# A recurrent gate kernel: keeping the last column of the traces on ScalarE instead of VectorE

**Profiler page.** The page is one execution under the profiler, slowest core; times in us unless marked ns, Lnnn a source line. Parts: engine busy times, 40 slices in busy tenths (PEclk is TensorE's granted clock), DMA queues, the critical chain, the costliest instruction groups (busy, mean ns, idle before and its releaser), DMA issues.

```text
span 539.4 us, 7941 instructions
## 1 busy us (share of the span) xinstructions
PE 521.9 (97%) x2834; PEld 452.9 (84%) x2834; DVE 458.3 (85%) x740; ACT 277.3 (51%) x521; POOL 35.8 (7%) x77
## 2 busy tenths in 40 slices
PE   8999689999999999999889999999999999999996
PEld 7898568898788988899668998889988898889875
DVE  6799999889967999649995899948997689989994
ACT  6868465641747346552374625654255632773252
POOL 0000003400002000110000100020000200002002
PEclk9999989999999999999999999999999999999998
DMA  7625302313003140061400404013120311005012
GB/s 246 241 80 158 70 9 78 119 41 86 33 0 117 40 117 0 11 186 41 117 1 0 142 17 117 1 70 86 32 85 0 118 41 40 0 2 156 2 39 80
DMA packets 32640, 37.93 MB, mean 70 GB/s; under 512 B 2770, under 2 KB 19666, under 8 KB 32610
## 3 DMA queue, kind: packets, MB, share of 16 engines
q1 hardware_dynamic: 32178, 37.14, 23.2%
q10 hardware_dynamic: 432, 0.41, 0.3%
HBM read 20.73 MB, written 8.42 MB: 54 GB/s over the span
## 4 chain that ended last, share of the span: by engine, by line
PE 58%; DVE 28%; ACT 6%; issue 3%; DMA 3%; POOL 1%; SPq 0%; DVEq 0%; POOLq 0%; ACTq 0%
PE psB L353 9%; PE psB L355 9%; PE psB L354 9%; DVE tr L1241 7%; PE psA L353 6%; PE psA L355 6%; PE psA L354 6%; PE psA L561 4%; PE psA L558 4%; PE psA L557 4%; DVE tr L1062 3%; DVE cts L1065 3%; DVE th L1062 3%; DVE tr L1169 2%; DMA xraw<-in_x_t 1%
## 5 line engine op out<-in xcount | busy, mean ns | idle before, releaser
L1241 DVE TENSOR_TENSOR_SCAN tr<-decay,tr_last,tr 128x512 f32<-128x512 f32 x64 | 78.5, 1269 | 0.0
L759 ACT ACTIVATE th<-th,half_b 128x512 f32<-128x512 f32 x32 | 23.1, 723 | 75.8 <-DVE th L1062 47.8
L353 PE MATMUL psA<-cts,wtemp 128*128 128x512 f32 x112 | 45.3, 404 | 9.9 <-DVE cts L1065 5.2
L1062 DVE SCALAR_TENSOR_TENSOR tr<-th,blend,mod 128x512 f32<-128x512 f32 x64 | 45.3, 749 | 1.3
L1065 DVE TENSOR_TENSOR cts<-tr,cts 128x512 fp32r<-128x512 f32 (+1 forms) x72 | 42.7, 594 | 4.2 <-ACT cts L736 2.0
L814 ACT ACTIVATE cts<-tr 128x512 fp32r<-128x512 f32 x32 | 21.5, 671 | 46.6 <-DVE tr L1250 46.6
L353 PE MATMUL psB<-xs_sgs,wl 128*128 128x512 f32 x116 | 45.2, 390 | 0.0
L354 PE MATMUL psB<-xs_sgs,wl 128*128 128x512 f32 x116 | 45.2, 390 | 0.0
L355 PE MATMUL psB<-xs_sgs,wl 128*128 128x512 f32 x116 | 45.1, 389 | 0.0
L354 PE MATMUL psA<-cts,wtemp 128*128 128x512 f32 x112 | 44.5, 397 | 0.0
L355 PE MATMUL psA<-cts,wtemp 128*128 128x512 f32 x112 | 44.3, 396 | 0.0
(11 more groups left out here) (243 smaller groups left out, 1449.4 us busy)
## 6 DMA issues: line engine op xcount, KB each, us to landing
out<-res SPq DMA_DIRECT2D x31, 256.0 KB, 2.2
xraw<-in_x_t SPq DMA_DIRECT2D x7, 1024.0 KB, 5.5
res<-normed SPq DMA_DIRECT2D x56, 128.0 KB, 2.7
mod<-mod_rows SPq DMA_DIRECT2D x8, 512.0 KB, 3.7
res<-in_w_g SPq DMA_DIRECT2D x4, 256.0 KB, 4.8
res<-in_w_temp SPq DMA_DIRECT2D x4, 256.0 KB, 3.4
xraw<-in_w_out SPq DMA_DIRECT2D x4, 256.0 KB, 3.3
xraw<-in_w_subj SPq DMA_DIRECT2D x1, 1024.0 KB, 5.5
```

The source lines that it names most:

```text
L353: pe.matmul(dst, w[HI], a[HI], start=start, stop=False)
L759: act.activation(th[:, o % 2], th[:, o % 2], ACT.Tanh, bias=half_b[:, V_BG + o:V_BG + o + 1], scale=0.5)\
L1062: return dve.scalar_tensor_tensor(out=dst, in0=a, scalar=s, in1=b, op0=op0, op1=op1)
L1241: dve.tensor_tensor_scan(buf, decay[:, 1 + d:2 + d].to_broadcast([P, N]), buf, tr_last[:, d, c:c + 1], ALU.mult, ALU.add).then_inc(trace, 1)
```

**Old kernel.**

| what | value |
|---|---|
| time, median of 3 runs (lowest to highest) | 541.02 us (540.62 to 541.08) |
| the profiled execution: its own time, its span | 541.45 us, 539.4 us |
| busy: TensorE, VectorE, ScalarE, GpSimd | 521.9, 458.3, 277.3, 35.8 us |
| chain that ended last, by engine | PE 58%, DVE 28%, ACT 6%, issue 3%, DMA 3%, POOL 1% |
| scans of the traces (L1241) | x64, 78.5 us busy, 1269 ns each |
| copies into `tr_last` (L1245) | x64, 144 ns each (median) |
| tiles whose scans of the traces lie in the chain | 0 (from 49.31 us), 1 (115.72), 3 (247.77), 7 (493.80) |

**Computes.**

```python
x = x + (einsum('bnh,boh->bno', x, W[subject_id]) + b[:, None, :])     # a weight chosen by subject; call it y
ctx = causal_ema(y, tau_ctx)                                           # h = alpha * h + y, along time
wg = sigmoid(einsum('btc,ec->bte', concatenate([y, ctx]), Wg) + bg)
gated = y * wg
mod = 0.5 + sigmoid(gelu(y @ Wn1.T + bn1) @ Wn2.T + bn2)               # two modulators, one for each trace
traces = [causal_ema(gated * mod[..., d, None], tau[d]) for d in (0, 1)]
temporal = sum(traces[d] * softmax(blend, axis=0)[d] for d in (0, 1))
gate = sigmoid(temporal @ Wtemp.T + btemp)
soma = gelu(y @ Wsoma.T + bsoma)
out = layernorm((soma * gate) @ Wout.T) * gamma + beta
return y + out                                                         # x is (2, 2048, 512), float32
```

**Patch.** In chunks 0, 1 and 2 of a tile ScalarE copies the last columns, each copy after the scan that it reads, and counts them in a semaphore of its own, `tr_kept`. VectorE's sum of such a chunk waits for ScalarE's two copies. In chunk 3 VectorE keeps them as before. ScalarE's new work stands at set places in its program, and in tile 0 the four splits of the output weight are put in other places around it.

```diff
--- before.py
+++ after.py
@@ -169,7 +169,7 @@
         soma_done = sem("soma_done")
         g_th, gated = sem("g_th"), sem("gated")
         q_mm, q_kept, g_sum = sem("q_mm"), sem("q_kept"), sem("g_sum")
-        trace = sem("trace")
+        trace, tr_kept = sem("trace"), sem("tr_kept")
         blended, bl_hi, bl_lo = sem("blended"), sem("bl_hi"), sem("bl_lo")
         t_th, sg_raw, sg_hi, sg_lo = sem("t_th"), sem("sg_raw"), sem("sg_hi"), sem("sg_lo")
         last_half, last_scaled, last_squared = (sem(f"last_{n}") for n in ("half", "scaled", "squared"))
@@ -228,6 +228,8 @@
                         for t in (soma, y)]
 
         last_halves = [(psA[:, KT - 1, :E // 2], slice(0, E // 2)), (psB[:, LAST_BANK[0], E // 2:], slice(E // 2, E))]
+
+        TRACE_STEPS = KT * 2 * D + D
 
         def tr_slot(c):
 
@@ -813,20 +815,28 @@
                     need(act, g_mm, n * KT + KT)
                 act.activation(apart(cts[:, tr_slot(c), HI]), timed(tr0[:, c % 2]), ACT.Copy).then_inc(bl_hi, 1)
 
+            def keep_traces(n, c):
+                for d, buf in enumerate((tr0[:, c % 2], tr1[:])):
+                    need(act, trace, n * TRACE_STEPS + c * 2 * D + D + d + 1)
+                    act.activation(tr_last[:, d, c:c + 1], buf[:, N - 1:N], ACT.Copy).then_inc(tr_kept, 1)
+
             def first_gates():
 
                 keep(0, 2)
                 gate(0, 0)
                 keep(0, 3)
                 split_out_weight(0)
-                split_out_weight(1)
+                keep_traces(0, 0)
                 gate(0, 1)
                 split_blend(0, 0)
+                split_out_weight(1)
                 split_out_weight(2)
+                gate(0, 2)
                 split_out_weight(3)
-                gate(0, 2)
+                keep_traces(0, 1)
                 split_blend(0, 1)
                 gate(0, 3)
+                keep_traces(0, 2)
                 split_blend(0, 2)
 
             def gates(n, b_next):
@@ -834,12 +844,15 @@
                 gate(n, 0)
                 keep(n, 1)
                 keep(n, 2)
+                keep_traces(n, 0)
                 gate(n, 1)
                 split_blend(n, 0)
                 keep(n, 3)
                 gate(n, 2)
+                keep_traces(n, 1)
                 split_blend(n, 1)
                 gate(n, 3)
+                keep_traces(n, 2)
                 split_blend(n, 2)
                 make_y(n + 1, b_next)
                 split_blend(n, KT - 1)
@@ -1212,15 +1228,14 @@
                                   rows_j.rearrange("p k (t b) -> p b k t", b=P // QP)).then_inc(turned, 1)
 
             def traces(n, first=False, last=False):
-                STEPS = 6
-                need(dve, trace, n * KT * STEPS)
+                need(dve, trace, n * TRACE_STEPS)
                 need(dve, blended, n * KT)
                 need(dve, ctx_lo, n * KT + KT)
                 if not first:
                     add_ctx(n, 0)
                 for c in range(KT):
                     s = c % 2
-                    base = n * KT * STEPS + c * STEPS
+                    base = n * TRACE_STEPS + c * 2 * D
                     need(dve, g_th, n * KT + c + 1)
                     if c >= 1:
                         need(dve, blended, n * KT + c)
@@ -1240,13 +1255,15 @@
                         dve.wait_ge(trace, base + d + 1)
                         dve.tensor_tensor_scan(buf, decay[:, 1 + d:2 + d].to_broadcast([P, N]), buf,
                                                tr_last[:, d, c:c + 1], ALU.mult, ALU.add).then_inc(trace, 1)
-                    for d, buf in enumerate((tr0[:, s], tr1[:])):
-                        dve.wait_ge(trace, base + D + d + 1)
-                        dve.tensor_copy(tr_last[:, d, c:c + 1], buf[:, N - 1:N]).then_inc(trace, 1)
-
+                    if c == KT - 1:
+                        for d, buf in enumerate((tr0[:, s], tr1[:])):
+                            dve.wait_ge(trace, base + D + d + 1)
+                            dve.tensor_copy(tr_last[:, d, c:c + 1], buf[:, N - 1:N]).then_inc(trace, 1)
                     if c == 0:
                         add_ctx(n, 1)
-                    dve.wait_ge(trace, base + D + D + 1)
+                    dve.wait_ge(trace, base + D + D + (1 if c == KT - 1 else 0))
+                    if c < KT - 1:
+                        dve.wait_ge(tr_kept, n * (KT - 1) * D + (c + 1) * D)
                     dve.tensor_tensor(tr0[:, s], tr0[:, s], tr1[:], ALU.add).then_inc(blended, 1)
                     if first and c == 0:
                         turn(n, 0, y)
@@ -1366,7 +1383,7 @@
                 if sequence_end:
                     dve.wait_ge(ctx_kept, TPB * KT)
                     link(dve.memset(ctx_last[:], 0.0))
-                    dve.wait_ge(trace, TPB * KT * 6)
+                    dve.wait_ge(trace, TPB * TRACE_STEPS)
                     link(dve.memset(tr_last[:], 0.0))
                 gate_soma_and_scan(n)
                 if boundary:
```

**After the run.** About level: a run takes 0.15% more time than it did.

| | before | after |
|---|---|---|
| time, median of 22 runs (lowest to highest) | 541.01 us (540.62 to 542.19) | 541.84 us (541.47 to 543.16) |
| ratio, 95% interval | | 1.0015 (1.0009 to 1.002) |
| the profiled execution: its own time, its span | 541.45, 539.4 us | 542.01, 540.0 us |

The kernel became 0.83 us slower. The interval leaves no doubt that it is slower, and the change is within 0.2%.

What follows compares the result with a forecast made beforehand. VectorE was taken to set the pace in tiles 0, 1, 3 and 7, TensorE in the others. Chunk 0's gain, chunks 1 and 2's loss and tile 0's extra gave -1.1 + 0.8 + 0.5 = +0.2 us: 541.3 us, range 540.3 to 542.5.

Steps and rivals of the forecast that it cites:

- no change beyond 0.2%: Whole kernel: time within 0.2% of before, chance 0.74; slower 0.19, faster by over 0.2% 0.07.
- Which tiles count: VectorE sets the pace in tiles 0, 1, 3 and 7; in the other four TensorE does, change worth nothing.
- The wait of chunks 1 and 2: Sum waits for ScalarE's copy and two hand-offs, starting 0.23 us after the scans, not 0.13: eight losses, 0.8 us.
- The prediction's way to 543.2 us: If ScalarE's one-column copy costs 0.37 us, eight sums each lose 0.32 us and tile 0's sum 1.05: about 2.2 us.
- The gain of chunk 0: Chunk 0: two copies leave VectorE, nothing next needs them; 0.27 us gained in each of four tiles, 1.1 us.
- Tile 0: Chunk 1: output weight split ahead of ScalarE's copies; sum 3.2 us after scans began, not 2.58, 0.5 us extra loss.

**Why the prediction was right.**

Forecast were 541.3 us, 540.3 to 542.5, and no change beyond 0.2%; measured were 541.84 us and +0.15%. The mechanism was right: a gain in chunk 0, a loss in chunks 1 and 2, an extra loss in tile 0. Two terms of the sum were mis-sized and a third was missing. That the change stayed within 0.2% was in part luck: the terms that the prediction had come, as measured, to 1.4 us, or 0.26%, and only the missing term brought it below 0.2%.

**Main cause.** In chunks 1 and 2 VectorE's sum of the two traces waits for a round trip over ScalarE: it started 0.34 us after the scans instead of 0.10, in tile 0 once 0.71. That cost 2.3 us; chunk 0 gave back 0.9 us and the end of the kernel about 0.6. With that wait taken away and the copies kept on ScalarE (they then read a constant, and the state carried from tile to tile is left out), the kernel took 539.38 us instead of 541.84. ScalarE's added work by itself costs nothing that shows.

**Which tiles count: right.** The prediction held that only tiles 0, 1, 3 and 7 set the end, since in the others TensorE does. In these four tiles the delays of chunks 1 and 2 add up to 2.3 us, in all eight to 3.7 us, and moving these two chunks back to VectorE measured 2.26 us.

**The wait of chunks 1 and 2: mis-sized.** The prediction priced the delay of one sum at 0.10 us, 0.8 us for eight. It was 0.24 us, 1.9 us for eight. The parts: ScalarE's copy of one column took 0.20 us and not the estimated 0.15 (between 0.06 and 0.2, an upper end that none of the prediction's rows shows); the hand-back from ScalarE took 0.11 us and not 0.04; and the old sum followed 0.10 to 0.11 us after the scans, where the prediction took 0.13 from tile 4, which runs in a loop. The hand-back was long because, in the tiles that are written out, the wait for ScalarE was an instruction of its own ahead of the sum, and the sum started 0.07 us behind it. With the sum's other wait, for its own scans, dropped, the sum itself waits for ScalarE; it came 0.27 us after the scans instead of 0.34, and the kernel took 541.11 us. The prediction's way to 543.2 us, a copy of one column at 0.37 us, did not come, since the copy took 0.20.

"ScalarE: Activation LUTs" of the Trainium skill, What ACT_TABLE_LOAD costs, gives an ACTIVATE with immediate scale and bias as 186 ns plus 0.833 ns for a column, which makes 187 ns here, an estimate from that page. The trace agrees within a tenth: 185 to 204 ns, median 203.

**The gain of chunk 0: a little too large.** Forecast were 0.27 us for each of four tiles, 1.1 us. The next add came 0.19 us earlier and the sum of chunk 0 0.21 to 0.23 us, 0.9 us together: the two copies of before began 0.08 us ahead of the scans' end and ended 0.08 us behind the next start, so their 0.27 us of duration was not the time that they took from the engine.

**Tile 0: right.** The prediction said that a split of the output weight on ScalarE would hold up the copies of chunk 1 and delay the sum by 0.6 us; it was 0.62. With the split moved behind the copies the sum came 0.34 us after the scans instead of 0.71, and the median was 541.54 us.

**The end of the kernel: missing.** By the terms above the change costs 1.4 us, and 0.83 was measured. Before, an instruction fetch fell into the last store of the result, which landed in 2.5 and 2.6 us in two traces; with the change, as in five variants of it, no fetch fell there and the store landed in 1.9 us. That gives back about 0.6 us, and 1.4 - 0.6 = 0.8. This rests on traces alone: no kernel moved the fetch and nothing else, so it is not isolated. It would also explain why the kernel with chunk 0 alone on ScalarE, which took 539.58 us, gained 1.5 us and not the 0.9 of its own mechanism.

So the forecast of -1.1 + 0.8 + 0.5 = +0.2 us was, by what the traces show, about -0.9 + 1.9 + 0.4 - 0.6 = +0.8 us.

**What to carry to other kernels.**

Moving a tiny operation to an idle engine pays where nothing reads its end soon, as in chunk 0 here, and costs where the next instruction waits for it: VectorE's own two copies put the sum off by 0.06 to 0.07 us (it started 0.10 to 0.11 us after the scans, against 0.04 with nothing in between), the round trip over ScalarE by 0.30. Count the hand-over, the fixed cost of the other engine and the hand-back, and look at what stands in that engine's queue ahead of it. When a wait on another engine already implies an older one, drop the older one, so that the wait that ends last stands on the instruction itself: here it was worth 0.07 us at each sum. Keeping both waits and changing their places was not tried.

**What the runs showed of the hardware.**

- A wait on an instruction of its own ahead of a VectorE instruction cost 0.07 us when it was the one that ended last: from the end of ScalarE's copy to the sum it took 0.11 us, and 0.04 us where the sum itself had that wait. Inside the loop of tiles 4 and 5 the sum itself has it, although there are two waits there too, and it started 0.27 us after the scans, against 0.34 in the other tiles.
- An instruction fetch of 0.01 MB can lengthen a store that runs beside it, as far as traces show it. In the two traces of the kernel before, the 0.3 us around its start have it at 9.9% and 13.7% of 16 engines' time, 0.47 and 0.66 us of one engine (0.099 x 16 x 0.3). In both the last nine packets of the store came behind it, one after the other, and the store landed 0.6 and 0.7 us later than in the other six traces. "Runtime: NRT & Kernel Launch" of the Trainium skill, Instruction fetch mechanics, calls the cost of crossing a block of instructions mostly hidden; these traces suggest that at the end of a kernel it is not.
- Changing the instructions moves such fetches: the last one of that queue began 1.7 and 1.9 us ahead of the end in the kernel before, 8.0 us in the changed one and 39.7 us in the one without the second wait. A difference of half a microsecond between two versions of a kernel may come from that.
- The start varies by 0.65 us between executions of the same kernel: the first scan of the traces began at 49.23 us in one trace and at 48.58 us in the other, so effects of 0.2 us were read from distances inside a stretch and not from the spans.
